# A fused attention, feed-forward and expert kernel: another order of the operations between the query ropes and the last output projection

## The chip, the cores and the metric

The kernel runs on all 8 cores of one Trainium2 chip. Each core takes two of the sixteen images and their texts, and no core talks to another. The time is device microseconds of the slowest core. A core has five engines with a queue each: TensorE (PE, matrix products and transposes, results into the eight banks of PSUM), VectorE (DVE), ScalarE (ACT), GpSimd (POOL, which works on SBUF alone here) and SyncE (SP, which issues transfers). An engine works through its own queue in order; engines wait for one another by semaphores.

## What is computed

The reference makes 64 tokens from each image, adds 128 text tokens, and runs four residual layers over the 192 tokens: a plain attention, a routed feed-forward, a windowed attention with 16 query heads on one key head, and a mixture of 32 experts. The change lies in the third layer:

```python
q = _rmsnorm(_rope(x @ wq.T), q_norm_w)          # 16 heads of 64
k = _rmsnorm(_rope(x @ wk.T), k_norm_w)          # one head of 64, shared
mask = (cols <= rows) & (rows - cols <= 128)
scores = jnp.where(mask, jnp.einsum('gtd,sd->gts', q, k) / 8.0, NEG)
out = jnp.einsum('gts,sd->gtd', softmax(scores), v)
h = h + out_heads_side_by_side @ wo.T
```

## The kernel before

A core has 2 x 192 = 384 token rows, in three tiles of 128: tile 0 is the first 128 tokens of image 0, tile 1 those of image 1, and tile 2 holds the last 64 tokens of both. `ORDER = (0, 2, 1)`: in code and text t0, t1 and t2 are the first, second and third tile *in the order of work*, so t1 is tile 2. Two halves k = 0, 1 of a tile's queries are eight heads each.

The path of one tile through the third layer, with the names in the code:

- `queries_projected` (PE) writes eight heads into a bank. `squares` (ACT) squares them: for some halves one instruction whose sums `query_squares` (DVE) forms, for others eight instructions that also sum (`SUMMED_BY`). `query_rope` (DVE, line 489) multiplies the bank by the cosine into `qa` and by the sine into `qb`; `rotate` (POOL, line 328) adds the two. `roots` (ACT) and `inverses` (DVE) give the inverse norms, and `scale` multiplies `qa` by them, on DVE (line 518) or POOL (line 353), as the table `SCALED_BY` says for each tile and half.
- The keys go the same way once for all tiles: `key_rope`, `keys_rotated`, `key_squares`, `keys_root`, `key_inverses`, `keys_scaled` (POOL), `keys_rounded` (ACT, the high part), `keys_low` (POOL, what the rounding left), `keys_transposed` (PE) and `keys_turned` (ACT) into `kh` and `kl`.
- `queries_transposed` (PE) turns four pairs of heads; `high` (ACT) keeps the rounded part as `qH`, `low` (DVE, line 522) what is left as `qL`.
- `scores` (PE) multiplies `qH` by `kh` for the row maxima; `row_max` (DVE, line 530) reads them from two banks, which the next `scores` can only overwrite after that. `maxima_transposed` (PE), `maxima` (ACT) and two transfers by SP (`m_rows`) put the negated maxima into a row of `qM`.
- `exponents` (PE) forms the exact exponents: `qH` by `kh`, `qL` by `kh`, `qH` by `kl`, and `qM` by the mask rows, two matmuls each (twice as many pieces for the last unit of t1). `probabilities` (ACT, line 758) takes the exponential.
- `contexts` (PE) multiplies by the values, in three parts n of a tile; `reciprocals` (DVE, line 536) and `normalised` divide by the row sums. `DIVIDED_BY` says who divides: ACT (line 735, one instruction per head) or DVE (line 549, one per part). `contexts_transposed` (PE), `contexts` of ACT (into `oT`) and `projected` (PE) finish the tile. On PE `warm(n, ...)` are n products of a constant tile whose result nobody reads.

What sets the order is the order in which the calls are written in the four engine blocks, and the waits in the functions. `by(SCALED_BY, ...)` and `divided(v)` find the semaphore and count for whichever engine the tables name. The bank that an instruction writes must have been read: `bank[B_TQ]`, `bank[B_S]`, `bank[B_O]` and `bank[B_X]` are shared by the tiles.

Behind the last `projected` come the residual, the router and the experts, which the change leaves as they are.

## Time and profile before

| what | value |
|---|---|
| time, median of 3 runs | 107.5 us (107.49 to 107.89) |
| time of the profiled execution | 107.8 us |
| its span, slowest core (core 5) | 106.0 us; the other cores 103.0 to 105.7 |
| mean granted TensorE clock, share of full speed | 0.887 on core 5, 0.869 to 0.901 over the cores |
| busy: PE, DVE, ACT, POOL | 84.4, 53.2, 48.3, 21.7 us |
| chain that ended last, share by engine | PE 62%, DVE 19%, ACT 12%, issue 3% |

All rows are of one profiled execution, on its slowest core. The clock is either full (1.00, 2.4 GHz) or half (0.50, 1.2 GHz); a value between means that it changed inside the stretch. A busy TensorE is not a TensorE at its peak: the rows model the end of a matmul, and a chain of small ones shows as one busy stretch. So it is the start of one row to the start of the next that tells what a piece takes from the queue, and the wait in brackets that tells where an engine stood still.

### The profile page before, as it was taken

How to read it: one execution, taken by the hardware profiler on the slowest of the kernel's cores; microseconds unless marked ns; L12 is line 12 of the kernel's file. 1: busy time of each engine (PE TensorE's matmuls, PEld its weight loads, DVE VectorE, ACT ScalarE, POOL GpSimd, SP SyncE). 2: the span in 40 equal slices, each digit the busy share in tenths (PEclk: the TensorE clock that was granted, in tenths of full speed). 3: DMA queues.
4: the chain of work that ended last, by engine and by line, in shares of the span. 5: the costliest groups of instructions: out<-in, count | busy, mean ns of one | idle time of the engine just before them, and what ended most of it. 6: DMA issues, size and time to landing. Idle time of an engine off the chain costs nothing.

```text
span 106.0 us, 2165 instructions; the slowest of 8 cores (103.0 to 106.0 us)
## 1 busy us (share of the span) xinstructions
PE 84.4 (80%) x844; PEld 57.0 (54%) x844; DVE 53.2 (50%) x167; ACT 48.3 (46%) x151; POOL 21.7 (20%) x32
## 2 busy tenths in 40 slices
PE   4999696999996941995369946649999969898980
PEld 1653452663652621653257736337789759564670
DVE  5653059798289999523895050402004304754540
ACT  5006598271297650029924552391740466523320
POOL 7308004100078956000419000000000000000000
PEclk9999999999999998558755998555799999999999
DMA  3999998000000000000000000000000000000001
GB/s 69 181 283 329 288 334 292 14 3 0 6 0 3 0 0 0 0 0 3 0 0 0 0 9 0 0 0 0 0 9 0 0 0 6 6 0 0 0 6 37
DMA packets 2361, 4.98 MB, mean 47 GB/s; under 512 B 640, under 2 KB 1456, under 8 KB 2352
## 3 DMA queue, kind: packets, MB, share of 16 engines
q1 hardware_dynamic: 1520, 2.75, 9.4%
q0 software_dynamic: 832, 2.10, 6.8%
q8 instruction: 7, 0.11, 0.5%
q14 instruction: 2, 0.02, 0.0%
HBM read 4.72 MB, written 0.10 MB: 45 GB/s over the span
## 4 chain that ended last, share of the span: by engine, by line
PE 62%; DVE 19%; ACT 12%; issue 3%; ACTq 0%; DVEq 0%
PE bank L805 55%; PE bank L824 7%; DVE qa L518 3%; DVE qa L489 3%; DVE negm L530 3%; DVE qb L489 2%; ACT on L735 2%; ACT oT L627 2%; DVE ssq L502 2%; ACT sq L698 2%; ACT p L758 1%; ACT L661 1%; DVE qL L522 1%; DVE h L421 1%; ACT sq L694 1%
## 5 line engine op out<-in xcount | busy, mean ns | idle before, releaser
L805 PE MATMUL bank<-idle 128*128 128x512 bf16 (+1 forms) x90 | 25.2, 423 | 1.5 <-DVE idle L364 1.5
L805 PEld LDWEIGHTS bank<-idle 128*128 128x128 bf16 x90 | 8.9, 111 | 10.5 <-issue 3.8
L758 ACT ACTIVATE p<-bank 128x512 f32<-128x512 f32 (+1 forms) x14 | 7.6, 591 | 14.4 <-PE bank L805 14.4
L805 PE MATMUL bank<-kh,qH 64*128 64x128 f32 (+2 forms) x48 | 6.6, 385 | 7.6 <-DVE negm L530 7.2
L530 DVE TENSOR_REDUCE negm<-bank 128x2 f32<-128x384 f32 (+2 forms) x16 | 8.2, 551 | 8.1 <-PE bank L805 8.1
L328 POOL TENSOR_TENSOR qa<-qa,qb 128x512 f32<-128x512 f32 x6 | 8.5, 1413 | 14.2 <-DVE qb L489 14.1
L805 PEld LDWEIGHTS bank<-kh,qH 64*128 64x128 f32 x48 | 5.3, 276 | 10.1 <-DVE negm L530 7.8
L805 PE MATMUL bank<-vx,p 128*64 128x65 f32 x192 | 8.1, 223 | 3.0 <-ACT on L735 2.2
L536 DVE RECIPROCAL rec<-bank 128x6 f32<-128x6 f32 (+2 forms) x9 | 1.6, 187 | 15.3 <-PE bank L805 15.3
L805 PEld LDWEIGHTS bank<-vx,p 128*64 128x64 f32 x192 | 7.3, 138 | 3.7 <-ACT on L735 2.3
L627 ACT ACTIVATE qH<-bank 128x512 fp32r<-128x512 f32 x6 | 3.6, 600 | 8.3 <-PE bank L824 8.3
L522 DVE TENSOR_TENSOR qL<-bank,qH 128x512 fp32r<-128x512 f32 x6 | 4.0, 684 | 5.3 <-ACT qH L627 5.3
L824 PE MATMUL bank<-fst,on 128*128 128x128 f32 x24 | 4.5, 329 | 2.6 <-ACT on L735 2.3
L824 PEld LDWEIGHTS bank<-fst,on 128*128 128x128 f32 x24 | 3.2, 167 | 4.6 <-issue 4.4
L489 DVE TENSOR_TENSOR qa<-bank,cst 128x512 f32<-128x512 f32 x6 | 4.1, 684 | 2.9 <-ACT sq L698 2.5
L627 ACT ACTIVATE oT<-bank 128x512 f32<-128x512 f32 x6 | 3.6, 602 | 4.1 <-PE bank L824 4.0
L805 PE MATMUL bank<-qH,kh 64*128 64x512 f32 x16 | 5.2, 571 | 0.1
L698 ACT ACTIVATE sq<-bank 128x64 f32<-128x64 f32 x24 | 4.9, 236 | 0.0
L698 ACT ACTIVATION_READ_ACCUMULATOR sq<-bank 128x1 f32 x24 | 4.8, 224 | 0.0
L805 PE MATMUL bank<-qL,kh 64*128 64x512 f32 x16 | 4.6, 501 | 0.0
L805 PE MATMUL bank<-qH,kl 64*128 64x512 f32 x16 | 4.4, 486 | 0.0
L824 PE MATMUL bank<-fst,qa 128*128 128x128 f32 x24 | 4.2, 304 | 0.2 <-DVE qa L518 0.2
(176 smaller groups left out, 166.1 us busy)
## 6 DMA issues: line engine op xcount, KB each, us to landing
qM<-masks POOLq DMA_DIRECT2D x1, 1536.0 KB, 10.5
wts<-weights SPq DMA_DIRECT2D x1, 944.0 KB, 10.2
w_raw<-wqkv SPq DMA_DIRECT2D x1, 576.0 KB, 8.1
wts<-weights SPq DMA_DIRECT2D x1, 353.0 KB, 5.4
mE<-masks POOLq DMA_DIRECT2D x1, 256.0 KB, 4.8
fst<-first SPq DMA_DIRECT2D x1, 244.0 KB, 2.9
cst<-shapes SPq DMA_DIRECT2D x1, 192.0 KB, 8.1
mS<-masks POOLq DMA_DIRECT2D x1, 192.0 KB, 4.5
```

What stands on the lines that cost most here:

```text
L328: gp.tensor_tensor(x, x, y[:, :, ::-1], ALU.add).then_inc(qc["rot_pool"], 1)
L489: ve.tensor_tensor(dst[:, t, 8 * k:8 * k + 8, :].rearrange("q h (i c) -> q h i c", c=2), q, angle[:, t, :, :].unsqueeze(1).broadcast_to([P ...
L502: ve.tensor_reduce(ssq[:, q_cols(t, k)], sq[:, k, :].rearrange("q (h d) -> q h d", h=8), AX_X, ALU.add).then_inc(qc["ssq_dve"], 1)
L518: ve.tensor_tensor(*scale_operands(t, k), ALU.mult).then_inc(qc["m_dve"], 1)
L522: ve.tensor_tensor(pairs(qL, t, k), turned(t, k), pairs(qH, t, k).bitcast(F32), ALU.subtract).then_inc(qc["lo_dve"], 1)
L530: ve.tensor_reduce(negm[:, at:at + count], src, AX_X, ALU.max, negate=True).then_inc(c["s_dve"], 1)
L627: return ac.activation(dst, src, ACT.Copy)
L698: ins = ac.activation(sq[:, k, cols], bank[B_Q[t, k]][:, cols], ACT.Square, accum_out=ssq[:, at:at + 1])
L735: ins = ac.activation(dst[:, h // 2, h % 2, :] if t == 2 else dst[:, h, :], src[:, h, 0:D], ACT.Copy, scale=rec[:, v, h:h + 1])
L758: ac.activation(dst.rearrange("s h t -> s (h t)"), bank[B_E[par]][rows, :], ACT.Exp).then_inc(c["e_act"], 1)
L805: return pe.matmul(dst, lhsT, rhs, start=start, stop=stop, skip_group_check=True)
L824: ins = pe.transpose(dst[0:cols, at:at + rows], s, eye)
```

## The change

Two tables change, and with them the engine of two steps: the first half of t1 is scaled by POOL too, so both halves are; and t0's contexts are divided by DVE, one instruction per part, like those of the other tiles. `normalised` of DVE now calls `reciprocals` itself. The calls of all four engines stand in another order. `queries_projected` takes the half k as an argument, so that other work can stand between the halves of t2; there is one wait more on PE (`lo_dve` of at least 3) ahead of four new warm products, and the counts of the others change. No product, exponential or reduction is added or left out, except 16 divisions per head on ACT that become three instructions on DVE.

```diff
-SCALED_BY = [("dve", "dve"), ("dve", "pool"), ("pool", "pool")]
-DIVIDED_BY = ("act", "dve", "dve")
+SCALED_BY = [("dve", "dve"), ("pool", "pool"), ("pool", "pool")]
+DIVIDED_BY = ("dve", "dve", "dve")
...
-            keys_rotated(), rotate(t0, 0), keys_scaled(), rotate(t0, 1), keys_low()
-            rotate(t1, 0), rotate(t1, 1), scale(t1, 1), rotate(t2, 0), rotate(t2, 1)
+            keys_rotated(), rotate(t0, 0), rotate(t0, 1), keys_scaled(), keys_low()
+            rotate(t1, 0), scale(t1, 0), rotate(t1, 1), scale(t1, 1), rotate(t2, 0), rotate(t2, 1)
...
-            key_rope(), roped(t0, 0), key_squares(), query_squares(t0, 0), query_rope(t0, 1, 0)
-            key_inverses(), inverses(t0), query_rope(t0, 1, 1), scale(t0, 0), roped(t1, 0), scale(t0, 1)
-            query_squares(t1, 0), query_squares(t1, 1), roped(t1, 1), inverses(t1), scale(t1, 0)
-            row_max(t0, 0), low(t0, 0), low(t0, 1), row_max(t0, 1), low(t1, 0), roped(t2, 0)
-            row_max(t1, 0), low(t1, 1), inverses(t2), row_max(t1, 1), roped(t2, 1), row_max(t1, 2)
-            row_max(t1, 3), low(t2, 0), low(t2, 1), reciprocals(t0, 0), reciprocals(t0, 1), reciprocals(t0, 2)
-            row_max(t2, 0), row_max(t2, 1)
+            key_rope(), roped(t0, 0), query_squares(t0, 0), roped(t0, 1), key_squares(), inverses(t0)
+            scale(t0, 0), key_inverses(), scale(t0, 1), roped(t1, 0), query_squares(t1, 0), query_squares(t1, 1)
+            query_rope(t1, 1, 0), row_max(t0, 0), inverses(t1), query_rope(t1, 1, 1), row_max(t0, 1)
+            low(t0, 0), low(t0, 1), low(t1, 0), row_max(t1, 0), query_rope(t2, 0, 0), row_max(t1, 1)
+            query_rope(t2, 0, 1), query_rope(t2, 1, 0), row_max(t1, 2), query_rope(t2, 1, 1), inverses(t2)
+            row_max(t1, 3), low(t1, 1)
+            normalised(t0, 0), low(t2, 0), low(t2, 1), row_max(t2, 0), normalised(t0, 1), row_max(t2, 1)
+            normalised(t0, 2)
...
-            squares(t0, 0), key_squares(), squares(t0, 1), keys_root(), roots(t0), squares(t1, 0)
-            keys_rounded(), squares(t1, 1), keys_turned(kh, 0, "kh_pe", "kh_act"), high(t0, 0), values()
-            high(t0, 1), keys_turned(kl, 1, "kl_pe", "kl_act"), roots(t1), high(t1, 0), maxima(t0), squares(t2, 0), high(t1, 1)
-            squares(t2, 1), roots(t2)
+            squares(t0, 0), squares(t0, 1), key_squares(), roots(t0), squares(t1, 0), squares(t1, 1)
+            keys_root(), values(), keys_rounded(), high(t0, 0), high(t0, 1), keys_turned(kh, 0, "kh_pe", "kh_act")
+            keys_turned(kl, 1, "kl_pe", "kl_act"), roots(t1), high(t1, 0), maxima(t0), squares(t2, 0)
+            high(t1, 1), squares(t2, 1), roots(t2)
             ac.activation(scrap[:, 2:3], zeros[:, 2:3], ACT.Exp)
-            probabilities(t0, 0), probabilities(t0, 1), high(t2, 0), maxima(t1), high(t2, 1)
-            normalised(t0, 0), probabilities(t1, 0), normalised(t0, 1), normalised(t0, 2)
-            contexts(t0, 0), probabilities(t1, 1), contexts(t0, 1), maxima(t2), probabilities(t1, 2)
-            probabilities(t2, 0), contexts(t1, 0), probabilities(t2, 1), contexts(t1, 1)
+            probabilities(t0, 0), probabilities(t0, 1), maxima(t1), high(t2, 0), high(t2, 1)
+            probabilities(t1, 0), probabilities(t1, 1), maxima(t2), probabilities(t1, 2)
+            contexts(t0, 0), contexts(t0, 1), probabilities(t2, 0), probabilities(t2, 1)
+            contexts(t1, 0), contexts(t1, 1)
...
-            queries_projected(t0), queries_projected(t1)
-            warm(11, B_XS), keys_transposed(0), warm(2, B_TQ[0]), queries_transposed(t0, 0), warm(4, B_TQ[1])
-            scores(t0, 0, last=False), queries_transposed(t0, 1), warm(2, B_XS), keys_transposed(1)
-            scores(t0, 0, first=False), scores(t0, 1), warm(3, B_XS)
-            queries_transposed(t1, 0), queries_projected(t2), maxima_transposed(t0)
-            scores(t1, 0), queries_transposed(t1, 1)
-            scores(t1, 1), scores(t1, 2), exponents(t0, 0), scores(t1, 3), exponents(t0, 1)
-            queries_transposed(t2, 0), contexts(t0, 0)
-            maxima_transposed(t1), queries_transposed(t2, 1), contexts(t0, 1), contexts(t0, 2), scores(t2, 0)
-            exponents(t1, 0), contexts_transposed(t0, 0), scores(t2, 1), exponents(t1, 1)
-            contexts_transposed(t0, 1), maxima_transposed(t2), exponents(t1, 2), projected(t0)
...
+            for t in ORDER[:2]:
+                queries_projected(t, 0), queries_projected(t, 1)
+            warm(15, B_XS), queries_transposed(t0, 0), warm(2, B_XS), queries_transposed(t0, 1)
+            keys_transposed(0), warm(2, B_TQ[3]), keys_transposed(1), scores(t0, 0), warm(6, B_XS), scores(t0, 1), warm(3, B_XS)
+            queries_transposed(t1, 0), maxima_transposed(t0), queries_projected(t2, 0), scores(t1, 0)
+            queries_projected(t2, 1), queries_transposed(t1, 1), scores(t1, 1), exponents(t0, 0), scores(t1, 2)
+            pe.wait_ge(qc["lo_dve"], 3)
+            warm(4, B_TQ[2]), scores(t1, 3), exponents(t0, 1), maxima_transposed(t1), contexts(t0, 0)
+            queries_transposed(t2, 0), queries_transposed(t2, 1), exponents(t1, 0), scores(t2, 0), contexts(t0, 1)
+            exponents(t1, 1), scores(t2, 1), contexts(t0, 2), exponents(t1, 2), maxima_transposed(t2)
+            contexts_transposed(t0, 0), contexts_transposed(t0, 1), contexts(t1, 0), exponents(t2, 0)
+            contexts(t1, 1), exponents(t2, 1), contexts(t1, 2), contexts(t2, 0), contexts_transposed(t1, 0)
+            contexts_transposed(t1, 1), contexts(t2, 1), contexts(t2, 2), projected(t0), contexts_transposed(t2, 0)
+            contexts_transposed(t2, 1), projected(t1), warm(2, 4), projected(t2)
```

Three places show how the queues themselves change. GpSimd, from the first query half on: 328 is `rotate`, 342 `keys_scaled`, 347 `keys_low`, 353 `scale`. Before:

```order
L328 TENSOR_TENSOR qa<-qa,qb 128x512
L342 TENSOR_TENSOR kk<-kk,ny 128x192
L328 TENSOR_TENSOR qa<-qa,qb 128x512
L347 TENSOR_TENSOR ks<-kk,ks 128x384
L328 TENSOR_TENSOR qa<-qa,qb 128x512 x2
L353 TENSOR_TENSOR qa<-qa,ny 128x512
```

Now:

```order
L328 TENSOR_TENSOR qa<-qa,qb 128x512 x2
L342 TENSOR_TENSOR kk<-kk,ny 128x192
L347 TENSOR_TENSOR ks<-kk,ks 128x384
L328 TENSOR_TENSOR qa<-qa,qb 128x512
L353 TENSOR_TENSOR qa<-qa,ny 128x512
L328 TENSOR_TENSOR qa<-qa,qb 128x512
L353 TENSOR_TENSOR qa<-qa,ny 128x512
```

Both query halves of t0 now stand ahead of the keys, and each half of t1 is scaled right behind its rotation.

VectorE, from the last scaling that it does for t1 (before) or the first rope of t1's second half (now): 518 is `scale`, 489 a rope product, 530 `row_max`, 522 `low`, 513 `inverses`. Row maxima over 128x4 are of t0, over 128x2 of t1. Before:

```order
L518 TENSOR_TENSOR qa<-qa,ny 128x512
L530 TENSOR_REDUCE negm<-bank 128x4 x2
L522 TENSOR_TENSOR qL<-bank,qH 128x2x256 x2
L530 TENSOR_REDUCE negm<-bank 128x4 x2
L522 TENSOR_TENSOR qL<-bank,qH 128x2x256
L489 TENSOR_TENSOR qa<-bank,cst 128x512
L489 TENSOR_TENSOR qb<-bank,cst 128x512
L530 TENSOR_REDUCE negm<-bank 128x2 x2
```

Now:

```order
L489 TENSOR_TENSOR qa<-bank,cst 128x512
L530 TENSOR_REDUCE negm<-bank 128x4 x2
L513 RECIPROCAL ny<-nx 128x16
L489 TENSOR_TENSOR qb<-bank,cst 128x512
L530 TENSOR_REDUCE negm<-bank 128x4 x2
L522 TENSOR_TENSOR qL<-bank,qH 128x2x256 x3
L530 TENSOR_REDUCE negm<-bank 128x2 x2
L489 TENSOR_TENSOR qa<-bank,cst 128x512
L530 TENSOR_REDUCE negm<-bank 128x2 x2
```

The row maxima of t0 moved ahead of the lower parts, and those of t1 ahead of the ropes of t2, one product of a rope between each two.

TensorE, from around t0's first context part: `vx,p` are contexts, `fst,qa` `queries_transposed`, `fst,negm` `maxima_transposed`, `kh,qH` and `mS,hot` `scores`, the rows from `qH,kh` to `qM,mE` `exponents`, `fst,on` `contexts_transposed`. Before:

```order
L824 MATMUL bank<-fst,qa 128x128 x4
L805 MATMUL bank<-vx,p 64x65 x12
L824 MATMUL bank<-fst,negm 16x128
L824 MATMUL bank<-fst,qa 128x128 x4
L805 MATMUL bank<-vx,p 64x65 x20
L805 MATMUL bank<-kh,qH 128x128 x8
L805 MATMUL bank<-mS,hot 128x4x64 x2
L805 MATMUL bank<-qH,kh 128x512 x2
L805 MATMUL bank<-qL,kh 128x512 x2
L805 MATMUL bank<-qH,kl 128x512 x2
L805 MATMUL bank<-qM,mE 128x512 x2
L824 MATMUL bank<-fst,on 128x128 x4
```

Now:

```order
L826 MATMUL bank<-fst,negm 16x128
L807 MATMUL bank<-vx,p 64x65 x12
L826 MATMUL bank<-fst,qa 128x128 x8
L807 MATMUL bank<-qH,kh 128x512 x2
L807 MATMUL bank<-qL,kh 128x512 x2
L807 MATMUL bank<-qH,kl 128x512 x2
L807 MATMUL bank<-qM,mE 128x512 x2
L807 MATMUL bank<-kh,qH 128x128 x8
L807 MATMUL bank<-mS,hot 128x4x64 x2
L807 MATMUL bank<-vx,p 64x65 x10
```

The second and third context part of t0 stood back to back; now the first exponents of t1 and the scores of t2 come ahead of the second, and the third stands further down. The transposes of t0's contexts (`fst,on`) moved behind all exponents of t1.

## Rows read from the trace of the kernel before

**Rows 1.** Stretches: length, each engine's busy time (instructions), granted clock, DMA

```profile
41.90:48.20 6.30, 5.85 (x24) 3.92 (x26) 2.64 (x5) 1.16 (x6) 0.00 (x0) 0.50 0.00 0
...
51.80:58.70 6.90, 5.63 (x31) 4.57 (x33) 4.88 (x10) 2.80 (x5) 3.63 (x4) 0.51 0.00 0
...
65.50:75.70 10.20, 7.91 (x45) 5.43 (x43) 2.04 (x4) 4.97 (x16) 0.00 (x0) 0.50 0.00 0
75.70:92.50 16.80, 15.54 (x277) 12.77 (x277) 5.24 (x18) 7.85 (x17) 0.00 (x0) 1.00 0.02 3
```

**Rows 2.** Timeline of PE: start, duration, work, [idle before <- releaser]

```profile
41.99 1.06 PE L805 MATMUL bank<-kh,qH 64*128 64x64 f32 x8 [3.56 <-DVE negm L530]
...
51.83 0.74 PE L805 MATMUL bank<-kh,qH 64*128 64x192 f32 x4 [2.48 <-DVE negm L530]
...
64.40 0.80 PE L805 MATMUL bank<-vx,p 128*64 128x65 f32 x20 [2.17 <-ACT on L735]
...
70.28 1.09 PE L824 MATMUL bank<-fst,on 128*128 128x128 f32 x4 [2.29 <-ACT on L735]
```

**Rows 3.** Timeline of all engines, around the scaling of t0

```profile
33.09 0.68 DVE L518 TENSOR_TENSOR qa<-qa,ny 128x512 f32<-128x512 f32 x1
...
33.69 0.69 DVE L489 TENSOR_TENSOR qa<-bank,cst 128x512 f32<-128x512 f32 x1
...
34.29 0.68 DVE L489 TENSOR_TENSOR qb<-bank,cst 128x512 f32<-128x512 f32 x1
...
34.87 1.00 POOL L347 TENSOR_TENSOR ks<-kk,ks 128x384 fp32r<-128x384 f32 x1
...
34.96 1.47 DVE L518 TENSOR_TENSOR qa<-qa,ny 128x512 f32<-128x512 f32 x1
```

**Rows 4.** Timeline of DVE: the row maxima of t0 and t1

```profile
40.62 1.27 DVE L530 TENSOR_REDUCE negm<-bank 128x4 f32<-128x512 f32 x2
...
50.72 1.01 DVE L530 TENSOR_REDUCE negm<-bank 128x2 f32<-128x384 f32 x2
```

**Rows 5.** Timeline of POOL: a rotation, and the scaling of t2

```profile
38.89 1.26 POOL L328 TENSOR_TENSOR qa<-qa,qb 128x512 f32<-128x512 f32 x1 [1.32 <-DVE qb L489]
...
56.38 2.05 POOL L353 TENSOR_TENSOR qa<-qa,ny 128x512 f32<-128x512 f32 x2
```

**Rows 6.** Timeline of ACT: squares of t2, table load, probabilities

```profile
47.81 0.20 ACT L698 ACTIVATE sq<-bank 128x64 f32<-128x64 f32 x1
...
52.06 1.28 ACT L772 ACT_TABLE_LOAD   x1
53.35 0.20 ACT L772 ACTIVATE scrap<-zeros 128x1 f32<-128x1 f32 x1
...
59.20 1.09 ACT L758 ACTIVATE p<-bank 128x512 f32<-128x512 f32 x2 [1.43 <-PE bank L805]
```

**Rows 7.** DMA issues: queue, transfer, size, us to landing

```profile
out<-o_sb SPq DMA_DIRECT2D x1, 32.0 KB, 2.3
```

**Rows 8.** Timeline of PE: scores, exponents, transposes and the last projection

```profile
71.30 1.06 PE L805 MATMUL bank<-kh,qH 64*128 64x64 f32 x8
...
72.53 0.63 PE L805 MATMUL bank<-qH,kh 64*128 64x512 f32 x2
72.96 0.63 PE L805 MATMUL bank<-qL,kh 64*128 64x512 f32 x2
...
75.63 0.54 PE L805 MATMUL bank<-qH,kh 64*128 64x512 f32 x2
76.00 0.39 PE L805 MATMUL bank<-qL,kh 64*128 64x512 f32 x2
76.23 0.39 PE L805 MATMUL bank<-qH,kl 64*128 64x512 f32 x2
...
85.01 1.09 PE L824 MATMUL bank<-fst,on 128*128 128x128 f32 x8
...
92.50 1.15 PE L805 MATMUL bank<-wts,oT 128*64 128x64 f32 x32
```

More of the change, by code:

```diff
@@ L538, in normalised @@
             def normalised(t, n):
+                reciprocals(t, n)
                 v = 3 * place[t] + n
@@ L551, in _ @@
             t0, t1, t2 = ORDER
-            key_rope(), roped(t0, 0), key_squares(), query_squares(t0, 0), query_rope(t0, 1, 0)
-            key_inverses(), inverses(t0), query_rope(t0, 1, 1), scale(t0, 0), roped(t1, 0), scale(t0, 1)
-            query_squares(t1, 0), query_squares(t1, 1), roped(t1, 1), inverses(t1), scale(t1, 0)
-            row_max(t0, 0), low(t0, 0), low(t0, 1), row_max(t0, 1), low(t1, 0), roped(t2, 0)
-            row_max(t1, 0), low(t1, 1), inverses(t2), row_max(t1, 1), roped(t2, 1), row_max(t1, 2)
-            row_max(t1, 3), low(t2, 0), low(t2, 1), reciprocals(t0, 0), reciprocals(t0, 1), reciprocals(t0, 2)
-            row_max(t2, 0), row_max(t2, 1)
+            key_rope(), roped(t0, 0), query_squares(t0, 0), roped(t0, 1), key_squares(), inverses(t0)
[6 more added lines that the diff above has]
+            normalised(t0, 2)
             for t in (t1, t2):
                 for n in range(3):
-                    reciprocals(t, n), normalised(t, n)
+                    normalised(t, n)
             def residual(g):
@@ L914, in _, with queries_projected @@
             ins.then_inc(b["kv_pe"], 1)
-            def queries_projected(t):
-                for k in range(2):
-                    if place[t] == 2:
-                        pe.wait_ge(qc["lo_dve"], k + 1)
-                    dst = bank[B_Q[t, k]][:, :]
-                    mm(dst, xsT[:, P * t:P * t + P], w_hi[:, 512 * k:512 * k + 512], True, False)
-                    mm(dst, xsT[:, P * t:P * t + P], w_lo[:, 512 * k:512 * k + 512], False, True).then_inc(qc["q_pe"], 1)
+            def queries_projected(t, k):
+                if place[t] == 2:
+                    pe.wait_ge(qc["lo_dve"], k + 1)
+                dst = bank[B_Q[t, k]][:, :]
+                mm(dst, xsT[:, P * t:P * t + P], w_hi[:, 512 * k:512 * k + 512], True, False)
+                mm(dst, xsT[:, P * t:P * t + P], w_lo[:, 512 * k:512 * k + 512], False, True).then_inc(qc["q_pe"], 1)
             def queries_read(t):
@@ L1083, in _ @@
-            scores(t1, 1), scores(t1, 2), exponents(t0, 0), scores(t1, 3), exponents(t0, 1)
-            queries_transposed(t2, 0), contexts(t0, 0)
-            maxima_transposed(t1), queries_transposed(t2, 1), contexts(t0, 1), contexts(t0, 2), scores(t2, 0)
-            exponents(t1, 0), contexts_transposed(t0, 0), scores(t2, 1), exponents(t1, 1)
-            contexts_transposed(t0, 1), maxima_transposed(t2), exponents(t1, 2), projected(t0)
-            contexts(t1, 0), contexts(t1, 1), exponents(t2, 0), contexts(t1, 2), exponents(t2, 1)
@@ L1089, in _ @@
-            contexts_transposed(t1, 0), contexts_transposed(t1, 1), contexts(t2, 0), projected(t1), contexts(t2, 1)
-            contexts(t2, 2), contexts_transposed(t2, 0), warm(1, B_S[1]), contexts_transposed(t2, 1)
-            warm(3, B_S[1]), projected(t2)
+            for t in ORDER[:2]:
+                queries_projected(t, 0), queries_projected(t, 1)
+            warm(15, B_XS), queries_transposed(t0, 0), warm(2, B_XS), queries_transposed(t0, 1)
+            keys_transposed(0), warm(2, B_TQ[3]), keys_transposed(1), scores(t0, 0), warm(6, B_XS), scores(t0, 1), warm(3, B_XS)
```

## The prediction

> **What bounds the kernel now.** Read first the stretches cut at the changes of TensorE's clock. Between 41.9 and 75.7 us the granted clock is 0.50 in three spells of 6.3, 6.9 and 10.2 us, and only from 75.7 on does it stay at 1.00 [rows 1]. Then read on PE's timeline what stood ahead of each spell: a standstill of 3.56, of 2.48 and of 2.17 us, the first two waiting for row maxima on DVE, the third for ScalarE's division of t0's contexts; a fourth of 2.29 us, for the same divisions, lies inside the third spell [rows 2]. What a spell costs is read from one pair of matmuls in the exponents: start to start 0.43 us at half clock (72.53 to 72.96), 0.23 at full (76.00 to 76.23) [rows 8]. So the middle of the kernel is a PE that waits for DVE, ACT and POOL in turn, and then works at half speed. From 75.7 on PE is busy 15.54 of 16.80 us at full clock [rows 1]: there PE itself is the bound.
>
> The sums below follow the new order from DVE's first scaling, which is issued at 33.1 us in both kernels, behind the same instructions but for a reciprocal of three columns. They are made for the profiled execution, 107.8 us with a span of 106.0, so 1.8 lie around the span; the median of the runs is 0.3 lower.
>
> **Prices.** On DVE a 128x512 product takes 0.60 start to start (33.09, 33.69, 34.29) [rows 3]; I take it for the ropes, the squares' sums, `low` and, alone, `scale`. A pair of row maxima takes 1.2 for t0's first unit, 1.0 for a unit of t1 [rows 4], and I take 0.7 for t0's second unit, which is half as wide. On POOL a rotation takes 1.26 and a scaling 1.02 [rows 5]. On ACT an eight-head square in single instructions is eight pairs of 0.20, so 1.6; a bank copied or exponentiated 0.55; the table load 1.28 [rows 6]. On PE at full clock exponents take 4 x 0.23 = 0.9, a four-pair transpose 0.55 (half of 1.09), scores of 64 columns 0.62 (half of the 1.23 from 71.30 to 72.53 at half clock) and at most 0.95 for 128 columns [rows 8], a part of ten contexts 0.8 [rows 2]; 512 columns of `warm` 0.23, as the pair. A handover between engines I count at 0.05 to 0.1.
>
> **Keys and t0.** The second rotation of t0 now stands ahead of `keys_scaled` on POOL. It starts behind the sine product, which only the keys' sum and a reciprocal (0.4 to 0.5) separate from DVE's scaling at 33.1, so it runs from about 32.8 to 34.1 and the scaling of the first half falls into it. The row to price that by: a scaling issued at 34.96 beside POOL's `keys_low` (34.87 to 35.87) took 1.47, not 0.68, and ended 0.56 after POOL did [rows 3]. So it ends at 34.7 instead of 33.8; bounds 0 and 0.9 us for the collision, and I take 0.9. The second half is scaled by 35.4, and `keys_scaled` follows (half the elements of the 1.00 us row, 0.5) to 36.0. Rounding 0.55, transposes 0.5, two `high` 1.1 and the copies of `kh`, about 0.7, put the first scores at 38.4 and their end at 39.3. The row maxima end at 40.5; before, 41.9 [rows 4]. PE has six warm products (1.4) over that wait, where it stood for 3.56 us. The four warm products more ahead of all this (15 for 11, 0.9 us) cost nothing: they end at 33.7, and PE waits for the scaling until 34.7 anyway.
>
> **To the second tile's scores.** Second scores 40.6 to 41.4, their maxima to 42.1 with three warm products beside them, transposes of t1 to 42.6, the turned maxima and one projected half to 43.3. ACT copies `qH` and the maxima by 43.4, where the scores of t1 start. POOL must have scaled t1's first half by 42.1: it ends `keys_low` at 37.7, rotates to 38.9, waits for the inverses behind t0's maxima (40.7) and ends at 41.8; the second half is ready at 44.1 and wanted at 44.4. The move to POOL is hidden, with 0.3 us to spare. PE's added wait, for t1's first `low`, is over too: that ends at 43.9 and PE comes to it at 47.2; behind it the warm products, t1's last scores and all exponents would stand.
>
> **The middle, 43 to 55.** Two engines set the end. DVE: from 33.1 to its last `low` of t1 stand 2 scalings 1.2, the collision 0.9, 4 ropes of t1 and 4 of t2 4.8, 2 square sums 1.2, the maxima 1.2 + 0.7 + 4 x 1.0 = 5.9, 4 `low` 2.4, reciprocals 0.5, and about 1.0 of waiting, 17.9 in all: 51.0. ACT: from 43.4 two squares 3.2, one `high` 0.55, the root 0.3, the load and a scrap instruction 1.5: the first probabilities start at 48.95. PE has had their exponents since 46.5 (t1's scores, half a projection, a transpose and the second scores fill it to 45.5); the second go from 49.6 to 50.6, their probabilities to 51.7, and t0's first context part can start at 51.2. The turned maxima of t1 leave ACT at 52.0. Their way to `qM` by SP has no row; the nearest, a small store from the same queue, lands in 2.3 us [rows 7], so 54.3, and t1's first exponents, which wait for it with their last pair, end at 54.6. That wait holds everything behind it on PE; bounds 0 and 2 us more.
>
> The Trainium skill (ScalarE: Activation LUTs, What ACT_TABLE_LOAD costs) puts about 1.38 us of draining on top of a 1.28 us load. By that the first probabilities would come 1.4 us later and the forecast would be 1.4 us higher. The rows show 52.06 + 1.28 and the next activation at 53.35 [rows 6]: no such drain, so the row decides.
>
> **From 54.6 on PE is the bound.** From 75.63 to the end of the last projection (92.50 + 1.15) PE took 18.0 us before [rows 8], 1.3 of them idle [rows 1]. The new order needs the same pieces less two warm products (0.5), plus what was done earlier before: scores of t2 0.95 + 0.62, two context parts of t0 1.6, the second exponents of t1 0.9, t0's two transposes 1.1, turned maxima 0.2, together 5.4. So 18.0 - 1.3 - 0.5 + 5.4 = 21.6, ending at 76.2 if nothing waits. I see no wait that must: DVE's divisions (0.2 and 0.6 a part) and ACT's exponentials (1.1 a unit) each have a piece of PE work of 0.9 or more ahead of their user. ScalarE's 16 divisions become three instructions and three reciprocals on DVE, 0.8 a part. The first stands ahead of t2's `low` there and waits for t0's first context part until 52.1, so t2's `low` end at 54.5 and its scores, which PE starts at 54.6, find their maxima's engine free. Behind the last projection lie 106.0 - 93.65 = 12.35 us, unchanged, and 0.3 more, since the first two tiles' projections now come late and their normalisation ends after the third's. Span 88.85, time **91 us** if the clock stays full.
>
> **The clock.** The walk leaves PE idle 1.0 us before t0's first transposes (15 warm products end at 33.7), then about 0.5, 0.7 and 0.3 until 38.4, and seven gaps of 0.3 to 0.7 between 46 and 55. None is near 2.17 us, but no row tells whether so many short ones side by side lower the clock. A spell at half clock lasted 6.3 to 10.2 us [rows 1]; one of 6.9 does 3.4 us of work less, 0 to 3.4 later by how much of it lies where DVE is the bound anyway, and I take 3. Eight cores must all escape it, since the slowest is timed.
>
> **Forecast and rivals.**
> - *One low spell on the slowest core*: 91 + 3 = 94, by the median 93.7. For it: two stretches with many gaps, eight cores. Against it: longer standstills are all gone. Chance 0.42; this is my forecast.
> - *No spell*: 91. Chance 0.32.
> - *Two spells*, around 37 and around 50: 97. Chance 0.13.
> - *POOL becomes the bound.* After `keys_low` it has four instructions in a row for t1, with 0.3 us to spare. If each takes 0.6 longer, as DVE's 0.9 us beside POOL suggests can happen the other way round, t1's second half is 2 us late and PE waits with it: 93. Chance 0.06. The Trainium skill (GPSIMD Engine Reference, Engine selection) advises against just this move: elementwise work with two inputs belongs on VectorE, being about twice as slow on GpSimd. The rows agree on the ratio (1.02 against 0.60), and by it the move costs 0.4 us of latency, which the walk has in it.
> - *Other waits that I do not see*, 98 to 107: 0.05.
> - *Slower than before*: the clock falls near 38 us, in the gaps while the keys are late, and does not rise again until the end of the projections. The 37.8 us from 38.4 to 76.2 hold some 33 us of PE work, and twice that gives about 124. It decides only if the low state lasts over 34 us (17 us lost); each spell in the rows ended after PE had been busy for most of 6 to 10 us. Chance 0.02.
>
> That the order doesn't do what it says is no rival: the queues are in order, and the listing shows them.
>
> **Range and chances.** 89 to 98 us holds the first four (0.93, less some 0.08 for misjudged prices at either end). A difference of 0.5% is about what can be told from no change. Faster 0.97, same 0.01, slower 0.02.
>
> **What would show it.** Right: PE shows no wait over 1.2 us between 34 and 76; t0's first row maxima end near 40.5; the scores of t1 start near 43.4; the first table load sits near 47.5; t1's first exponents end near 55; the last projection ends near 76 to 80. The scaling of t0's first half takes about 1.5 us, that of the second 0.6. Wrong: a granted clock of 0.50 over more than 10 us; PE waiting for POOL's `qa` at t1; exponents waiting long for `qM`; or DVE still in t1's maxima at 54.

## Result and profile after

| what | before | after |
|---|---|---|
| time, median | 107.57 us (107.30 to 107.92, 10 runs) | 91.77 us (91.18 to 93.25, 10 runs) |
| ratio | | 0.8518, interval [0.8484, 0.8552] |
| profiled execution, and span of its slowest core | 107.8, 106.0 (core 5) | 91.22, 89.3 (core 7) |
| mean granted clock over the cores | 0.869 to 0.901 | 0.981 to 1.000 |

The kernel is 15 % faster. The medians are of all executions; the ratios leave out those in which the cores of one half of the chip ran longer than the others, or the time lay over 1.5 % above the fastest. In the list of cores three kinds stand side by side, one of each here: core 4 undisturbed, core 5 with a spell of low clock, core 7 with a late start (last section).

```profile
core 4: 87.4 us, clock 0.999
core 5: 88.3 us, clock 0.981
core 7: 89.3 us, clock 1.000
```

Core 7, which sets the time, had its full clock throughout. The stretches of core 7 (length, busy time of PE, PEld, DVE, ACT and POOL with instruction counts, granted clock, DMA share, GB/s) stand against [rows 1]:

```profile
34.00:39.00 5.00, 4.09 (x31) 2.70 (x32) 4.28 (x9) 3.10 (x10) 3.03 (x3) 1.00 0.00 0
39.00:44.00 5.00, 4.89 (x33) 2.81 (x32) 4.60 (x10) 1.75 (x12) 3.32 (x3) 1.00 0.00 0
44.00:49.00 5.00, 4.05 (x35) 2.59 (x33) 4.77 (x10) 4.88 (x29) 1.26 (x1) 1.00 0.01 2
49.00:55.00 6.00, 5.09 (x54) 3.36 (x53) 3.89 (x9) 3.21 (x7) 3.28 (x3) 1.00 0.02 4
55.00:60.00 5.00, 5.00 (x80) 4.24 (x80) 3.34 (x9) 2.17 (x4) 0.00 (x0) 1.00 0.00 0
...
70.00:77.00 7.00, 6.92 (x153) 5.77 (x151) 3.33 (x13) 3.96 (x7) 0.00 (x0) 1.00 0.02 5
```

The three half-speed spells of 6.3, 6.9 and 10.2 us are gone, and from 55 on PE is the bound (busy 5.00 of 5.00 and later 6.92 of 7.00 us), as it was before only from 75.7. PE's timeline on core 7 (start, duration, work, [idle before <- releaser]), against [rows 2, 8]:

```profile
34.28 0.66 PE L826 MATMUL bank<-fst,qa 128*128 128x128 f32 x4 [1.05 <-DVE qa L518]
...
37.76 0.66 PE L807 MATMUL bank<-kh,qH 64*128 64x128 f32 x8 [0.30 <-issue]
...
39.98 0.63 PE L807 MATMUL bank<-kh,qH 64*128 64x64 f32 x8
...
42.89 0.47 PE L807 MATMUL bank<-kh,qH 64*128 64x192 f32 x4
...
48.65 0.47 PE L807 MATMUL bank<-kh,qH 64*128 64x192 f32 x4 [0.56 <-DVE negm L530]
...
51.57 0.92 PE L807 MATMUL bank<-vx,p 128*64 128x65 f32 x24 [0.35 <-ACT p L760]
...
54.78 0.50 PE L807 MATMUL bank<-qM,mE 64*128 64x512 f32 x2 [0.37 <-DMA qM<-mT]
...
75.77 1.15 PE L807 MATMUL bank<-wts,oT 128*64 128x64 f32 x32
```

Where PE stood 3.56, 2.48, 2.17 and 2.29 us, its longest wait between 34 and 77 is now 1.05. The rows of DVE, then POOL, then ACT on core 7, against [rows 3, 4], [rows 5] and [rows 6]:

```profile
32.86 1.37 DVE L518 TENSOR_TENSOR qa<-qa,ny 128x512 f32<-128x512 f32 x1
34.15 0.16 DVE L507 RECIPROCAL ny<-nx 128x3 f32<-128x3 f32 x1
34.24 0.66 DVE L518 TENSOR_TENSOR qa<-qa,ny 128x512 f32<-128x512 f32 x1
...
38.59 1.29 DVE L530 TENSOR_REDUCE negm<-bank 128x4 f32<-128x512 f32 x2 [0.72 <-PE bank L807]
39.80 0.24 DVE L513 RECIPROCAL ny<-nx 128x16 f32<-128x16 f32 x1
```

```profile
32.42 1.26 POOL L328 TENSOR_TENSOR qa<-qa,qb 128x512 f32<-128x512 f32 x1 [0.52 <-DVE qb L489]
...
40.18 1.04 POOL L353 TENSOR_TENSOR qa<-qa,ny 128x512 f32<-128x512 f32 x1 [2.05 <-DVE ny L513]
41.18 1.27 POOL L328 TENSOR_TENSOR qa<-qa,qb 128x512 f32<-128x512 f32 x1
42.54 1.05 POOL L353 TENSOR_TENSOR qa<-qa,ny 128x512 f32<-128x512 f32 x1
```

```profile
47.31 1.28 ACT L774 ACT_TABLE_LOAD   x1
48.61 0.20 ACT L774 ACTIVATE scrap<-zeros 128x1 f32<-128x1 f32 x1
48.72 1.05 ACT L760 ACTIVATE p<-bank 64x512 f32<-64x512 f32 x2
...
51.94 0.27 ACT L629 ACTIVATE mT<-bank 16x128 fp32r<-16x128 f32 x1
```

DVE's first scaling shares its time with POOL's rotation of 32.42 and takes 1.29 us to the next start, the second, alone, 0.57 (34.24 to 34.81). The load of the table is followed at once, 0.02 us later, as in [rows 6].

### The profile page after: what moved, and what is told of

Same layout as the page of the kernel before. It is cut to its first block, busy times and chain, and to the rows that moved or that the text cites. A ratio compares the mean times of both kernels' runs of the same rounds, so it can differ in the third digit from the quotient of the medians.

```text
span 89.3 us, 2168 instructions; the slowest of 8 cores (87.4 to 89.3 us)
## 1 busy us (share of the span) xinstructions
PE 78.2 (88%) x852; PEld 51.5 (58%) x852; DVE 53.1 (59%) x169; ACT 44.4 (50%) x135; POOL 21.8 (24%) x33
## 4 chain that ended last, share of the span: by engine, by line
PE 58%; ACT 15%; DVE 13%; issue 5%; POOL 2%; DMA 2%; SPq 1%; ACTq 0%; DVEq 0%; POOLq 0%
PE bank L807 53%; PE bank L826 5%; ACT sq L700 4%; ACT p L760 2%; DMA qM<-mT 2%; DVE qa L489 1%; ACT L774 1%; ACT L663 1%; DVE qb L489 1%; POOL ks L347 1%; POOL kk L342 1%; DVE negm L530 1%; DVE h L421 1%; SPq L286 1%; ACT sq L696 1%
## 5 line engine op out<-in xcount | busy, mean ns | idle before, releaser
L807 PE MATMUL bank<-idle 128*128 128x512 bf16 (+1 forms) x98 | 26.1, 410 | 1.5 <-DVE idle L364 1.5
L328 POOL TENSOR_TENSOR qa<-qa,qb 128x512 f32<-128x512 f32 x6 | 7.6, 1271 | 5.4 <-DVE qb L489 5.4
L807 PEld LDWEIGHTS bank<-kh,qH 64*128 64x128 f32 x48 | 3.5, 185 | 3.4 <-DVE negm L530 2.5
L550 DVE TENSOR_TENSOR on<-bank,rec 128x384 f32<-128x384 f32 (+2 forms) x9 | 4.6, 513 | 1.3 <-PE bank L826 1.1
L807 PE MATMUL bank<-kh,qH 64*128 64x128 f32 (+2 forms) x48 | 4.2, 280 | 1.3 <-DVE negm L530 0.9
L353 POOL TENSOR_TENSOR qa<-qa,ny 128x512 f32<-128x512 f32 x4 | 4.1, 1044 | 2.1 <-DVE ny L513 2.1
L826 PE MATMUL bank<-fst,qa 128*128 128x128 f32 x24 | 3.6, 277 | 1.1 <-DVE qa L518 1.1
L634 ACT ACTIVATE rs<-mv,ln_eps 128x3 f32<-128x3 f32 (+2 forms) x5 | 1.5, 296 | 6.0 <-DVE mv L389 4.6
L807 PE MATMUL bank<-qH,kh 64*128 64x512 f32 x16 | 4.2, 466 | 0.2 <-ACT p L760 0.2
L489 DVE TENSOR_TENSOR qb<-bank,cst 128x512 f32<-128x512 f32 x6 | 4.0, 671 | 0.0
```

Source lines behind the costliest of these rows:

```text
L328: gp.tensor_tensor(x, x, y[:, :, ::-1], ALU.add).then_inc(qc["rot_pool"], 1)
L353: gp.tensor_tensor(*scale_operands(t, k), ALU.mult).then_inc(qc["m_pool"], 1)
L489: ve.tensor_tensor(dst[:, t, 8 * k:8 * k + 8, :].rearrange("q h (i c) -> q h i c", c=2), q, angle[:, t, :, :].unsqueeze(1).broadcast_to([P ...
L550: ve.tensor_tensor(dst, src, by, ALU.mult).then_inc(c["o_dve"], 1)
L807: return pe.matmul(dst, lhsT, rhs, start=start, stop=stop, skip_group_check=True)
L826: ins = pe.transpose(dst[0:cols, at:at + rows], s, eye)
```

## The experiments

The theory: the 15.8 us have three sources, PE's half clock, ScalarE's division of t0, and the two standstills for DVE ahead of it. The rivals: the clock alone (the new order would then be worth nothing where the clock is full), or the order alone (the low clock would lie where DVE is the bound anyway). In the diffs `-` and `+` are against the kernel named.

### Before, with PE's standstills filled

Five groups of `warm`, 45 products, in the four standstills and one shorter wait, with two waits on PE that keep the banks safe; nothing else moves.

```diff
-            scores(t0, 0, first=False), scores(t0, 1), warm(3, B_XS)
+            scores(t0, 0, first=False), warm(14, B_XS), scores(t0, 1), warm(3, B_XS)
...
-            scores(t1, 1), scores(t1, 2), exponents(t0, 0), scores(t1, 3), exponents(t0, 1)
+            pe.wait_ge(qc["lo_dve"], 3)
+            warm(10, B_TQ[2]), scores(t1, 1), warm(4, B_TQ[2]), scores(t1, 2), exponents(t0, 0), scores(t1, 3), exponents(t0, 1)
...
-            maxima_transposed(t1), queries_transposed(t2, 1), contexts(t0, 1), contexts(t0, 2), scores(t2, 0)
-            exponents(t1, 0), contexts_transposed(t0, 0), scores(t2, 1), exponents(t1, 1)
+            maxima_transposed(t1), queries_transposed(t2, 1), contexts(t0, 1), warm(8, B_S[1]), contexts(t0, 2), scores(t2, 0)
+            exponents(t1, 0)
+            pe.wait_ge(qc["lo_dve"], 5)
+            warm(9, B_X[0]), contexts_transposed(t0, 0), scores(t2, 1), exponents(t1, 1)
```

> The kernel before, its order kept, with warm products in the four standstills of TensorE (14 for the 3.56 us, 10 and 4 for the 2.48 and 1.13 us, 8 for the 2.17 us, 9 for the 2.29 us) and two waits so that the banks are free. Theory that the new order gains by shorter chains and the clock is only part of it: the clock stays full, the chains stay, 100 to 104 us. Theory that the clock is nearly all: 92 to 96 us. If the clock falls all the same: 106 to 108 us.

Measured 99.49 us (99.19 to 99.60), ratio 0.9252 [0.9212, 0.9292], the clock 1.000 on all eight cores. On its slowest core:

```profile
42.00 0.63 PE L805 MATMUL bank<-kh,qH 64*128 64x64 f32 x8 [0.44 <-DVE negm L530]
...
59.89 0.80 PE L805 MATMUL bank<-vx,p 128*64 128x65 f32 x20 [0.32 <-ACT on L735]
```

The scores that waited 3.56 us still start at 42.00 (41.99 in [rows 2]): DVE delivers no earlier. So products that nobody reads give 8.0 us by keeping the clock up. The result lies between the two ranges, half a us below the first: in the old order the low clock cost half of the 15.8 us, and the other 7.8 must come from the order.

### Before, with VectorE dividing t0

```diff
-DIVIDED_BY = ("act", "dve", "dve")
+DIVIDED_BY = ("dve", "dve", "dve")
...
-            row_max(t1, 3), low(t2, 0), low(t2, 1), reciprocals(t0, 0), reciprocals(t0, 1), reciprocals(t0, 2)
+            row_max(t1, 3), low(t2, 0), low(t2, 1), reciprocals(t0, 0), normalised(t0, 0)
+            reciprocals(t0, 1), normalised(t0, 1), reciprocals(t0, 2), normalised(t0, 2)
...
-            normalised(t0, 0), probabilities(t1, 0), normalised(t0, 1), normalised(t0, 2)
+            probabilities(t1, 0)
```

> The kernel before with one table changed: VectorE divides the contexts of the first tile (reciprocal and one product a part) in place of ScalarE's 16 single divisions; all else in the old order. Theory that ScalarE's divisions are two of the four standstills (2.17 and 2.29 us) and that these cost a low spell of the clock besides: 101 to 105 us. Rival, that PE meets the next wait behind them (the probabilities, the maxima row): 106 to 107.5 us.

Measured 101.47 us (100.03 to 101.71), ratio 0.9373 [0.9285, 0.9462]. PE's timeline, and the stretch in which the third spell stood:

```profile
41.84 1.06 PE L806 MATMUL bank<-kh,qH 64*128 64x64 f32 x8 [3.56 <-DVE negm L530]
...
63.27 0.80 PE L806 MATMUL bank<-vx,p 128*64 128x65 f32 x20 [1.37 <-DVE on L549]
```

```profile
65.00:76.00 11.00, 10.99 (x163) 8.67 (x159) 3.42 (x8) 4.70 (x11) 0.00 (x0) 1.00 0.01 2
```

The standstill of 2.17 is 1.37, that of 2.29 is gone, and the third spell with them; the standstills of 3.56 and 2.48 (2.65 here) and the first two spells stay. How much of the 6.1 us is clock and how much is division, the next run tells.

### Both of these

As the filled kernel before, with this division, and the fill behind it cut from 8 and 9 to 5 and 0 `warm`, the wait ahead of the 9 with it.

> The kernel before with TensorE's standstills filled (as in the filled kernel before, 99.5) and, besides, VectorE dividing tile 0's contexts, with the fill of the two standstills behind that division cut from 8 and 9 to 5 and 0 matmuls. Theory (the division on ScalarE costs nothing but the two standstills behind it, which shrink from 2.17 to 1.4 and from 2.29 to 0): 99.5 - 0.8 - 2.3 = 96.4, so 95.8 to 97.2 at full clock. The rest of the way to the changed kernel, 4.5 to 5, is then the two earlier standstills (3.56 and 2.65 in the kernel before). Rival (another wait takes their place, as the division was only the last of several to come): 98.5 to 99.5, or the clock falls again and it is over 100.

Measured 96.38 us (96.06 to 96.59), ratio 0.8998 [0.8926, 0.9070], clock 1.000 on all cores. Of the waits that the division left, 0.19 us remain:

```profile
59.02 0.80 PE L806 MATMUL bank<-vx,p 128*64 128x65 f32 x20 [0.19 <-DVE on L549]
```

At full clock ScalarE's division cost 3.1 us (99.49 to 96.38), as large as the 0.8 + 2.3 of the two standstills; the other 3.0 of the 6.1 fall to the third spell, by subtraction. That leaves 4.6 to the kernel after (96.38 to 91.77), by subtraction the rest of the new order. That most of it is the two earlier standstills is not shown one by one. (The expectation's 2.65 us is the wait with VectorE dividing; core 5 of the kernel before has 2.48 [rows 2].)

### After, without the fill

The 17 `warm` between t0's transposes and t1's last scores are left out.

```diff
-            warm(15, B_XS), queries_transposed(t0, 0), warm(2, B_XS), queries_transposed(t0, 1)
-            keys_transposed(0), warm(2, B_TQ[3]), keys_transposed(1), scores(t0, 0), warm(6, B_XS), scores(t0, 1), warm(3, B_XS)
+            warm(15, B_XS), queries_transposed(t0, 0), queries_transposed(t0, 1)
+            keys_transposed(0), keys_transposed(1), scores(t0, 0), scores(t0, 1)
...
-            warm(4, B_TQ[2]), scores(t1, 3), exponents(t0, 1), maxima_transposed(t1), contexts(t0, 0)
+            scores(t1, 3), exponents(t0, 1), maxima_transposed(t1), contexts(t0, 0)
```

> The changed kernel without the 17 warm products between the first tile's query transposes and the second tile's last scores (2, 2, 6, 3 and 4). Theory that the short gaps alone do not hold the clock and the warm products do: low spells around 40 and 50 us, 94 to 98 us. Rival, that the new order has no gap long enough to matter: 91 to 92.5 us.

Measured 95.55 us (94.19 to 98.17), 3.8 more than after by the medians; its fastest execution is 0.9 above the slowest of after. The mean clock is 0.907 to 0.926 over the cores. Two stretches inside the first low spell of its slowest core:

```profile
38.40:42.00 3.60, 2.20 (x18) 1.74 (x16) 2.00 (x4) 0.10 (x1) 1.13 (x2) 0.50 0.00 0
42.00:48.00 6.00, 5.84 (x25) 3.78 (x25) 4.17 (x8) 2.78 (x19) 2.19 (x2) 0.50 0.01 1
```

The clock falls at about 37.5 us, behind waits of PE of 1.06, 0.26 and 0.73 us, and no wait inside the spell is longer than 1.40, yet it lasts until about 51: short waits side by side are enough. The order needs its fill.

### After, with t2's ropes in one piece ahead of t1's maxima

```diff
-            low(t0, 0), low(t0, 1), low(t1, 0), row_max(t1, 0), query_rope(t2, 0, 0), row_max(t1, 1)
-            query_rope(t2, 0, 1), query_rope(t2, 1, 0), row_max(t1, 2), query_rope(t2, 1, 1), inverses(t2)
+            low(t0, 0), low(t0, 1), low(t1, 0), roped(t2, 0)
+            row_max(t1, 0), row_max(t1, 1), roped(t2, 1), row_max(t1, 2), inverses(t2)
```

> The changed kernel with one piece of VectorE's order put back: both products of a query half of the third tile's ropes ahead of the row maxima of the second tile's units 0 and 1, and of unit 2. Theory that TensorE's scores wait for those maxima and everything behind them moves: the third tile's squares are ready near 44.7, so unit 0's maxima come 2.3 us later, 93.5 to 96 us. Rival, that ScalarE (squares, table load) sets the end there and VectorE has room: 91.5 to 92.5 us.

Measured 94.27 us (93.56 to 95.26), ratio 0.8739 [0.8681, 0.8797]. PE's timeline and the stretch behind it:

```profile
45.85 0.47 PE L807 MATMUL bank<-kh,qH 64*128 64x192 f32 x4 [2.50 <-DVE negm L530]
```

```profile
48.00:52.00 4.00, 4.00 (x20) 2.21 (x20) 2.39 (x7) 0.51 (x2) 3.24 (x3) 0.50 0.00 0
```

Two lines of DVE's order bring back the standstill of before (2.50 for 2.48) and a spell behind it, of some 10 us on this core (mean clock 0.945) and of 3.4 on the seven others (0.981), which all had the same wait (2.49 to 2.51). That the maxima and the ropes alternate is worth 2.5 us by the medians, the standstill itself and the spell together.

### After, with the short waits filled too

```diff
-            warm(4, B_TQ[2]), scores(t1, 3), exponents(t0, 1), maxima_transposed(t1), contexts(t0, 0)
+            warm(7, B_TQ[2]), scores(t1, 3), warm(1, B_TQ[2]), exponents(t0, 1), maxima_transposed(t1), warm(2, B_TQ[2]), contexts(t0, 0)
```

> The changed kernel with six more warm products where TensorE still stands still between 47 and 52 us (3 more ahead of the second tile's last scores, 1 ahead of the first tile's second exponents, 2 ahead of its first contexts). Theory that the half-clock spell of about 3.4 us that three of the eight cores show near 50 us comes from these gaps (0.56, 0.18 and 0.35 us, with 0.33 ahead of them) and costs about 1 us: the clock is 1.00 on all cores and the time 91.0 to 91.4 us, ratio to the kernel before 0.845 to 0.850. Rival, that the added products delay real work or the spell is hidden: 91.7 to 92.5 us.

Measured 91.17 us (89.57 to 92.70). Once more, beside the last two runs below:

> The changed kernel with six more fill matmuls around the first probabilities, once more, for an interval beside the next two. 90.7 to 91.3 median, no core below full clock; 89.6 where no core starts late.

Measured 91.46 us (89.55 to 92.29), where 90.7 to 91.3 was expected. In 11 of these 12 executions no core is below 0.998, while in 11 of 12 of the kernel after one to four cores show 0.981. So the short spell of cores 1, 2 and 5 of the kernel after comes from the waits of 46 to 52 us. What it costs is read by comparing core 5 with core 4, which reach t0's first context part at the same time. First core 5's timeline and stretches, then core 4's timeline:

```profile
50.06 1.57 PE L807 MATMUL bank<-vx,p 128*64 128x65 f32 x24 [0.35 <-ACT p L760]
51.56 1.91 PE L826 MATMUL bank<-fst,qa 128*128 128x128 f32 x8
...
54.20 0.39 PE L807 MATMUL bank<-qM,mE 64*128 64x512 f32 x2
```

```profile
50.00:52.00 2.00, 1.94 (x26) 1.85 (x27) 0.30 (x2) 0.67 (x2) 1.00 (x1) 0.50 0.00 0
52.00:54.00 2.00, 2.00 (x14) 1.64 (x14) 1.11 (x2) 1.10 (x2) 0.00 (x0) 0.68 0.05 12
```

```profile
50.05 0.92 PE L807 MATMUL bank<-vx,p 128*64 128x65 f32 x24 [0.35 <-ACT p L760]
...
53.24 0.49 PE L807 MATMUL bank<-qM,mE 64*128 64x512 f32 x2 [0.36 <-DMA qM<-mT]
```

The spell lasts some 3.4 us and makes core 5 late by 0.96 (54.20 for 53.24); it would be 1.3, but the wait for `qM` covers 0.36. The median gains 0.3 to 0.6, less than that, since something else makes cores late too (last section).

### After, with parts of the old assignment

ScalarE divides t0 again (on VectorE `reciprocals` stand where `normalised` stood); in the second run VectorE scales t1's first half again (and `scale(t1, 0)` leaves POOL's queue).

```diff
-DIVIDED_BY = ("dve", "dve", "dve")
+DIVIDED_BY = ("act", "dve", "dve")
...
-            probabilities(t1, 0), probabilities(t1, 1), maxima(t2), probabilities(t1, 2)
+            normalised(t0, 0), probabilities(t1, 0), normalised(t0, 1), probabilities(t1, 1), normalised(t0, 2), maxima(t2), probabilities(t1, 2)
```

> The changed kernel with one part undone: ScalarE divides the contexts of the first tile again (16 single divisions of 0.22 us, 1.3, 1.1 and 1.1 us a part), each part queued ahead of the next probabilities. Theory that in the new order they fall beside PE work of the second tile and delay its probabilities only by what does not fit: 92.0 to 93.5 us. Rival, that they bring back the two standstills of over 2 us and a spell of half clock: 95 to 98 us.

```diff
-SCALED_BY = [("dve", "dve"), ("pool", "pool"), ("pool", "pool")]
+SCALED_BY = [("dve", "dve"), ("dve", "pool"), ("pool", "pool")]
...
-            query_rope(t1, 1, 0), row_max(t0, 0), inverses(t1), query_rope(t1, 1, 1), row_max(t0, 1)
+            query_rope(t1, 1, 0), row_max(t0, 0), inverses(t1), query_rope(t1, 1, 1), scale(t1, 0), row_max(t0, 1)
```

> The changed kernel with one part undone: VectorE scales the first half of the second tile, behind the sine product of the second half, as its inverse norms come. Theory that the scaling then meets GpSimd's rotation of the second half and waits for it (0.7 to 1.3 us besides its own 0.6), with the first tile's second row maxima behind it: 92.5 to 94.5 us. Rival, that it is ready before TensorE wants it and VectorE has room: 91.5 to 92.2 us.

The first took 92.67 us (90.69 to 92.80). Core by core it is little: from t0's first context part to the start of the last projection, the six cores that kept the full clock take 24.70 to 24.82 us, and the five such cores of the kernel after 24.17 to 24.32. What cost 3.1 us in the old order costs about 0.5 in the new one. The second took 91.48 (91.25 to 91.55), ratio 0.8500 [0.8479, 0.8522]: no difference in the time, and my expectation of 0.7 to 2.7 more missed. DVE's and then POOL's row, on its slowest core, show why:

```profile
40.87 0.68 DVE L518 TENSOR_TENSOR qa<-qa,ny 128x512 f32<-128x512 f32 x1
```

```profile
41.03 1.64 POOL L328 TENSOR_TENSOR qa<-qa,qb 128x512 f32<-128x512 f32 x1 [2.53 <-DVE qb L489]
```

The scaling fills 0.6 us of DVE in which it had waited 0.23 for the next scores, POOL's rotation beside it takes 1.64 for 1.27, and PE's later wait for t1's last maxima is 0.55, as it was with POOL scaling (0.56). What is left is small but there: from t0's first scores to its first context part all eight cores take 14.05 to 14.08 us, in the kernel after 13.78 to 13.82. So the move to GpSimd gains 0.27 us, too little for the medians to show. The Trainium skill (GPSIMD Engine Reference, Engine selection) calls two-input elementwise work about twice as slow on GpSimd. The rows show 1.04 for 0.66, some 1.6 times, and the slower engine is still the better place here by those 0.27 us.

### Two attempts at the rest

The first takes the wait of 0.37 us behind the last projection: `projected(t1)` moves ahead of the last two transposes, so that the residual can start earlier.

```diff
-            contexts_transposed(t2, 1), projected(t1), warm(2, 4), projected(t2)
+            projected(t1), contexts_transposed(t2, 1), warm(2, 4), projected(t2)
```

> The changed kernel with one call moved: the second tile's projection between the two last transposes, 0.5 us earlier. Theory that the end waits for the first two tiles' normalisation (TensorE stands 0.37 us for it after the last projection) and not for the last projection: 0.3 to 0.4 us less, ratio to the kernel before 0.847 to 0.850. Rival, that the last projection then waits for ScalarE's copy of the last transposes: no change, or 0.3 us more.

Measured 91.92 us (91.03 to 92.44), ratio 0.8514 [0.8480, 0.8547]: no change. The wait went and another came, for ACT's copy of the transposes:

```profile
77.33 1.15 PE L807 MATMUL bank<-wts,oT 128*64 128x64 f32 x32 [0.32 <-ACT oT L629]
```

The second, on top of the filled kernel after, has 5 for 9 `warm` at the start, in the first layer; a variant adds two behind the transposes there.

```diff
-            warm(9, 7)
+            warm(5, 7)
             pe.wait_ge(ln["xn0"], 1)
```

> As the last, and five fill matmuls of 512 columns ahead of the first image transposes where nine stood. In the changed kernel these nine take 2.12 us on some cores (TensorE at 2.4 GHz from about 6.3 us on) and 3.79 on others, core 7 among them (at 1.2 GHz until about 10.2), and there the transposes start 1.3 us after their input is ready. Theory (the surplus fill, not the slow clock itself, makes these cores late): transposes at 8.95 where they stood at 10.23, the next matmuls at 1.2 GHz give back up to 0.4 of it; slowest core 88.0 to 88.6, median 90.0 to 90.6. Rival (the clock's late rise costs the same wherever the work stands, or comes later still when TensorE waits): 91.0 to 92.

> As the last, with two fill matmuls of 512 columns behind the first image transposes, in the wait for ScalarE's copy of them (0.57 to 0.70 us). Theory: two take 0.43 at 2.4 GHz and are hidden, and 0.85 at 1.2 GHz, 0.2 to 0.3 past the wait: 90.2 to 90.8, like the last within 0.3. Rival (the rise of the clock hangs on these standstills too): faster than the last by 0.5 or more.

What it rests on is the first point of the last section. Measured 91.38 (89.72 to 92.50), in the rival's range and not in the theory's, and 90.38 us (89.95 to 94.67; ratio 0.8434 [0.8368, 0.8499]), where the same as the last within 0.3 was expected. The variant has the lowest median of all runs here, but its interval touches that of the kernel after, and the run without the two `warm` is no faster than the filled kernel (91.46): a version that is surely faster by this is not shown.

## Why the prediction was right in most and wrong in one step

**The walk at full clock.** It gave 91, with a span of 88.85; core 7, at full clock, has 89.3 and 91.22 us. In both kernels the slowest core is of the kind that starts late (last section), which the walk contains without knowing it. By its steps:

| step | walk | after, core 7 |
|---|---|---|
| first scaling of t0 ends | 34.7 | 34.2 |
| first scores of t0 | 38.4 | 37.76 |
| their maxima end | 40.5 | 39.9 |
| scores of t1 start | 43.4 | 42.89 |
| POOL's scalings of t1 end | 41.8, 44.1 | 41.2, 43.6 |
| first table load | 47.5 | 47.31 |
| first context part of t0 | 51.2 | 51.57 |
| `qM` landed | 54.3 | 54.7 |
| last projection ends | 76.2 | 76.92 |

The sizes that were off cancel in part, which is luck. The collision of scaling and rotation cost 0.7 (1.29 for the 0.60 of a lone one), where 0.9 was taken, and DVE was 0.23 earlier at the start. The scaling ended 0.55 behind POOL's rotation, as the row had it (0.56); what was off is the end of the rotation, 33.7 and not 34.1. From 48.7 on it went late: t0's first context part had been put at 51.2 and came at 51.57, and the transfer of the maxima took 2.5 us (52.21 to 54.74), for which the nearest row had 2.3. From the first exponents of t1 to the end of the last projection the sum gave 21.6 and PE took 21.8 (55.12, where its next piece starts, to 76.92). Behind the last projection the sum had 12.65, with 0.3 for a late normalisation; PE does wait 0.37 us there, but the whole stretch took 12.4, as before. That POOL's scaling is hidden, with "0.3 us to spare", held: its second ended at 43.6, and PE wanted it at 44.00, where it did not wait.

**The table load.** The Trainium skill (ScalarE: Activation LUTs, What ACT_TABLE_LOAD costs) would have added 1.38 us of draining. Both traces have the next activation 0.01 to 0.02 us behind the 1.28 us load, and the load 0.02 us behind the activation ahead of it, and the forecast without the drain was the right one.

**The clock, the step that failed.** The likeliest case was "one low spell on the slowest core: 91 + 3 = 94", with 6.9 us of spell priced at 3, because the spells that it read in the trace of before lasted 6.3 to 10.2. Its occurrence was judged fairly: in four of the five executions of 92.0 to 92.4 us the slowest core has a mean clock of 0.981, in the six of 91.2 to 91.5 it has 0.998 or more. The size was wrong: 3.4 us long and 0.96 us late, a third of the price. So the case was worth 92, not 94, and the time of the profiled execution is that of the rival without a spell. What failed is the step from "a spell at half clock lasted 6.3 to 10.2 us" to a spell of 6.9 here. Those lengths are of core 5 alone. On cores 1 and 7 of the same execution, two spells of 3.4 us stand where core 5 has the one of 10.2, behind the same two waits for ScalarE (2.15 and 2.29 us on core 1, 2.17 and 2.29 on core 5). Core 1 of the kernel before:

```profile
62.30:65.70 3.40, 3.40 (x30) 2.52 (x26) 1.48 (x3) 0.00 (x0) 0.00 (x0) 0.50 0.00 0
69.10:72.50 3.40, 3.40 (x21) 2.31 (x19) 0.76 (x2) 1.41 (x3) 0.00 (x0) 0.51 0.00 0
```

So the length that came was on record beside the ones that were taken. The run with t2's ropes in one piece says the same: behind 2.50 us the clock was low for 3.4 us on seven cores and for some 10 on the eighth. Equal waits give short and long spells; what decides the length stays open.

**The rest.** POOL did not become the bound, PE has no wait over 1.2 us between 34 and 77, and the clock rose again soon, so that the slower case had no part.

**Where the 15.8 us come from**, by the runs: 8.0 from the clock (107.5 to 99.5, with the order unchanged), 3.1 from the division of t0 taken off ScalarE (99.5 to 96.4), and 4.6 from the rest of the order, by subtraction. With the short spells filled as well the last term is 4.9 to 5.2 (96.4 to 91.5 and 91.2), since the kernel after is not at full clock on every core. The prediction had these as one walk; that the clock alone is half of it was in no sum of mine. The scaling on GpSimd is worth some 0.3.

## What to carry to other kernels

Where TensorE waits for other engines, read the granted clock ahead of the waits: half of what this order gained could be had from the clock alone, by 45 unread products in the standstills and without moving any other work. An order that removes the long waits still needs its fill, since short waits side by side lower the clock as well. Before pricing a low spell, read its length on every core of the trace: one core's spells were three times as long as another's behind equal waits. What an assignment to an engine costs depends on the order around it: the same division cost 3.1 us in one and some 0.5 in the other.
